# A different order on four engines at the start of the expert tiles: the one-hot multiply, two exponentials and three shared down parts

### What is the reference?

```python
x = hidden_states.reshape(-1, h)              # 2048 x 128
logits = x @ gate_w
top_v, top_i = jax.lax.top_k(logits, K)       # K = 2 of E = 8
top_p = jax.nn.softmax(top_v, axis=-1)
combine = jnp.zeros((T, E)).at[arange(T)[:, None], top_i].add(top_p)
g = jnp.einsum('th,ehi->tei', x, Wg)          # I = 352
u = jnp.einsum('th,ehi->tei', x, Wu)
d = jnp.einsum('tei,eih->teh', silu(g) * u, Wd)
expert_out = jnp.einsum('te,teh->th', combine, d)
shared = silu(x @ Sg) * (x @ Su) @ Sd         # Sg, Su: 128 x 176
return expert_out + shared
...
x = x + _L0_ffn_ref(_L0_cond_ref(...), ...)
x = x + _L1_ffn_ref(_L1_cond_ref(...), ...)   # behind the part shown here
```

### What does the change do?

GpSimd multiplies ohhi between its second and third shared product. ScalarE takes the two exponentials ahead of silus 4 and 5. Of the shared down parts only part 0 stays ahead of tile 0; part 1 goes ahead of tile 1's gate and up products, part 2 ahead of tile 2's and part 3 behind them. VectorE's products 6 and 7 move behind tile 0's hidden product, and its four groups of small routing operations behind the tiles 2 to 5 in place of 0 to 3.

```diff
--- before.py
+++ after.py
@@ -485,12 +485,16 @@
                 r = shared_rows[n % 2]
                 nc.gpsimd.tensor_tensor(sact[r, n // 2, n % 2], sgl[r, n % 2], sul[r, n % 2], ALU.mult).then_inc(s_sact, 1)
 
-            for n in range(4):
-                shared_product(n)
-            pool.wait_ge(s_sact, 4)
+            shared_product(0)
+            shared_product(1)
+            pool.wait_ge(s_sact, 2)
             pool.wait_ge(s_onehot, 1)
             nc.gpsimd.tensor_tensor(ohhi[:], ohhi[:], token_h[:].rearrange("p k t -> p (k t)").unsqueeze(1).broadcast_to(
                 [P, SLOT_TILES, 2 * NT]), ALU.mult).then_inc(s_ohx, 1)
+            pool.wait_ge(s_ohx, 1)
+            shared_product(2)
+            shared_product(3)
+            pool.wait_ge(s_sact, 4)
             pool.wait_ge(s_h0st, 16 * NB)
             pool.wait_ge(s_slots, 1)
             for j in range(SLOT_TILES):
@@ -656,18 +660,17 @@
                     else:
                         nc.scalar.activation(sul[64:64 + FB, 1], bank[rest][64:64 + FB, :], ACT.Copy).then_inc(s_ssu, 1)
 
-            for n in range(6):
+            for n in range(4):
                 shared_silu(n)
             act.wait_ge(s_cd, 1)
             nc.scalar.activation(ce[:], cd[:], ACT.Exp).then_inc(s_ce, 1)
             act.wait_ge(s_dlt, 1)
             nc.scalar.activation(edl[:], dlt[:], ACT.Exp).then_inc(s_edl, 1)
             nc.scalar.activation(warm[:], cbias[:], ACT.Silu)
-            shared_silu(6)
-            shared_silu(7)
+            for n in range(4, 8):
+                shared_silu(n)
             act.wait_ge(s_h0st, 16 * NB)
             shared_down_copy(0)
-            shared_down_copy(1)
 
             def silu(j, r, ring):
                 act.wait_ge(s_G, j + 1)
@@ -682,11 +685,12 @@
                 nc.scalar.activation(hidT[:, r], bank[4 + r][:, 0:3 * P], ACT.Copy).then_inc(s_he, 1)
 
             silu(0, 0, False)
+            shared_down_copy(1)
+            silu(1, 1, False)
+            hidT_copy(0, 0, False)
             shared_down_copy(2)
-            silu(1, 1, False)
+            silu(2, 0, True)
             shared_down_copy(3)
-            hidT_copy(0, 0, False)
-            silu(2, 0, True)
             hidT_copy(1, 1, False)
             silu(3, 1, True)
             hidT_copy(2, 0, True)
@@ -1021,7 +1025,6 @@
             pe.wait_ge(s_sh, 32)
             pe.wait_ge(s_slots, 1)
             shared_down(0)
-            shared_down(1)
 
 
             def turn_x(j, r4, ring, gathers):
@@ -1069,19 +1072,25 @@
             experts = [expert_of(0)]
             for j in range(SLOT_TILES + 3):
                 if j == 1:
-                    shared_down(2)
+                    shared_down(1)
+                    pe.wait_ge(s_ssl, 2 * NB - 1)
+                if j == 3:
                     pe.wait_ge(s_ssl, 2 * NB)
                     pe.wait_ge(s_sactv, NB)
-                if j == 2:
-                    shared_down(3)
-                if j == 3:
+                    down(0, 0, False, experts[0])
                     pe.wait_ge(s_sde, NB)
                 if 2 <= j < SLOT_TILES + 2:
                     turn_hid(j - 2, j % 2, j >= 4)
-                if j >= 3:
-                    down(j - 3, (j - 3) % 2, j >= 4, experts[j - 3])
+                if j >= 4:
+                    down(j - 3, (j - 3) % 2, True, experts[j - 3])
+                if j == 2:
+                    shared_down(2)
                 if j < SLOT_TILES:
                     gate_up(j, j % 2, j >= 2, experts[j])
+                if j == 1:
+                    pe.wait_ge(s_sactv, NB - 1)
+                if j == 2:
+                    shared_down(3)
                 if j + 1 < SLOT_TILES:
                     turn_x(j + 1, (j + 1) % 4, True, (j + 1) // 4 + 1)
                     experts.append(expert_of(j + 1))
@@ -1543,8 +1552,6 @@
                 v.tensor_copy(ysb[:, r4], bank[down_bank(j)][:, 0:P]).then_inc(s_ye, 1)
 
             row_softmax()
-            shared_product(6)
-            shared_product(7)
 
             def b1_by_w2(e, c):
 
@@ -1560,17 +1567,23 @@
 
             dve.wait_ge(s_hpad, 1)
             xgT_copy(0, 0, False)
-            for j in range(4):
-                xgT_copy(j + 1, (j + 1) % 2, j >= 1)
+            xgT_copy(1, 1, False)
+            hidden(0, 0, False)
+            shared_product(6)
+            shared_product(7)
+            for j in range(1, 6):
+                xgT_copy(j + 1, (j + 1) % 2, True)
                 hidden(j, j % 2, j >= 2)
                 if j >= 2:
                     y_copy(j - 2, j - 2, None)
-
-                (row_first_expert, row_second_expert, row_weights, token_weights)[j]()
-            for j in range(4, 6):
-                xgT_copy(j + 1, (j + 1) % 2, True)
-                hidden(j, j % 2, True)
-                y_copy(j - 2, j - 2, None)
+                if j == 2:
+                    row_first_expert()
+                if j == 3:
+                    row_second_expert()
+                if j == 4:
+                    row_weights()
+                if j == 5:
+                    token_weights()
             dve.wait_ge(s_fold, 64)
             with dve.Fori(1, ROUNDS - 1) as jj:
                 for u in range(4):
```

### Where does the old version spend its time?

The page is one execution under the profiler, slowest core; times in us unless marked ns, Lnnn a source line. Parts: engine busy times, 40 slices in busy tenths (PEclk is TensorE's granted clock), DMA queues, the critical chain, the costliest instruction groups (busy, mean ns, idle before and its releaser), DMA issues.

```text
span 368.8 us, 8659 instructions
## 1 busy us (share of the span) xinstructions
PE 331.5 (90%) x2789; PEld 268.2 (73%) x2795; DVE 244.7 (66%) x628; ACT 192.3 (52%) x399; POOL 175.0 (47%) x200
## 2 busy tenths in 40 slices
PE   6976979999999999989999999999998988899800
PEld 3852658777777777979999999999866866654300
DVE  2279046566666665458878878877649796459995
ACT  1247213344444445537878788788567454267810
POOL 1608445344444420471877878765155260046780
PEclk9989689999999999999999999999999999999965
DMA  7992098522222230145536536532830000000013
GB/s 215 357 391 72 20 380 306 184 62 59 55 63 57 54 57 28 38 124 141 152 120 181 169 105 190 156 95 92 88 29 2 6 4 0 2 0 1 1 32 82
DMA packets 24930, 38.44 MB, mean 104 GB/s; under 512 B 4168, under 2 KB 17872, under 8 KB 24256
## 3 DMA queue, kind: packets, MB, share of 16 engines
q1 hardware_dynamic: 22080, 33.06, 30.0%
q0 software_dynamic: 2272, 4.66, 4.9%
q10 hardware_dynamic: 544, 0.26, 0.3%
HBM read 32.26 MB, written 5.70 MB: 103 GB/s over the span
## 4 chain that ended last, share of the span: by engine, by line
PE 77%; DVE 12%; POOL 3%; ACT 3%; issue 2%; DMA 1%; SPq 1%; DVEq 0%; POOLq 0%; ACTq 0%
PE bank L1058 7%; PE bank L1041 7%; PE bank L1122 7%; PE bank L1042 6%; PE bank L1123 6%; PE bank L1124 6%; PE bank L1050 3%; DVE xs L1799 3%; PE bank L1140 3%; PE bank L1309 3%; PE bank L1142 3%; PE bank L1143 3%; PE bank L1191 2%; PE bank L1093 2%; DVE xs L1812 2%
## 5 line engine op out<-in xcount | busy, mean ns | idle before, releaser
L499 POOL DMA_INDIRECT xg<-h_rows,slot_tok x39 | 37.1, 951 | 50.7 <-PE bank L1031 45.5
L1122 PE MATMUL bank<-x1T_hi,w_hi 128*128 128x256 f32 x192 | 55.3, 288 | 1.1 <-DVE x1T_lo L1618 1.0
L1123 PE MATMUL bank<-x1T_lo,w_hi 128*128 128x256 f32 x192 | 54.3, 283 | 0.0
L1124 PE MATMUL bank<-x1T_hi,w_lo 128*128 128x256 f32 x192 | 54.3, 283 | 0.0
L1630 DVE TENSOR_TENSOR hb_lo<-bank,hb_hi 128x512 fp32r<-128x512 f32 x48 | 33.2, 691 | 22.2 <-ACT hb_hi L745 20.7
L676 ACT ACTIVATE prod<-bank 128x352 f32<-128x352 f32 x39 | 18.1, 464 | 54.5 <-PE bank L1042 54.5
L513 POOL DMA_INDIRECT yg<-y_rows,pos_u x32 | 33.5, 1048 | 25.9 <-DMA y_rows<-ysb 17.2
L745 ACT ACTIVATE hb_hi<-bank 128x512 fp32r<-128x512 f32 x48 | 28.7, 599 | 23.9 <-DVE bank L1648 15.0
L1122 PEld LDWEIGHTS bank<-x1T_hi,w_hi 128*128 128x128 f32 x192 | 36.7, 191 | 2.0 <-issue 1.5
L1123 PEld LDWEIGHTS bank<-x1T_lo,w_hi 128*128 128x128 f32 x192 | 36.8, 192 | 0.0
L1124 PEld LDWEIGHTS bank<-x1T_hi,w_lo 128*128 128x128 f32 x192 | 36.8, 191 | 0.0
(11 more groups left out here) (300 smaller groups left out, 780.3 us busy)
## 6 DMA issues: line engine op xcount, KB each, us to landing
wk<-in_wexp SPq DMA_DIRECT2D x16, 512.0 KB, 4.7
w12in<-in_w SPq DMA_DIRECT2D x2, 2048.0 KB
wk<-in_wexp SPq DMA_DIRECT2D x16, 256.0 KB, 2.9
wgu<-in_wgu SPq DMA_DIRECT2D x1, 2816.0 KB, 10.8
y_rows<-ysb SPq DMA_DIRECT2D x39, 64.0 KB
wd<-in_wd SPq DMA_DIRECT2D x1, 1536.0 KB, 14.0
xT<-in_xT SPq DMA_DIRECT2D x1, 1024.0 KB, 6.0
h_rows<-h0r SPq DMA_DIRECT2D x4, 256.0 KB, 7.1
```

Of the source, the lines that this page charges most:

```text
L499: nc.gpsimd.indirect_dma_start(out=xg[:, j % 4, :], out_offset=None, in_=h0_rows, in_offset=bass.IndirectOffsetOnAxis(ap=slot_tok[:, j:j + ...
L1122: mm(o, w_hi[k][:, a:a + P], x1T_hi[:, par], start=True, stop=False)
L1123: mm(o, w_hi[k][:, a:a + P], x1T_lo[:, par], start=False, stop=False)
L1124: last = mm(o, w_lo[k][:, a:a + P], x1T_hi[:, par], start=False, stop=True)
```

### What were the times without the change?

| what | value |
|---|---|
| time, median of 3 runs | 370.5 us (368.94 to 370.81) |
| the profiled execution's own time | 370.6 us |
| its span in the trace | 368.8 us |
| TensorE (PE) busy | 331.5 us, 90% of the span |
| VectorE (DVE) busy | 244.7 us, 66% |
| ScalarE (ACT) busy | 192.3 us, 52% |
| GpSimd (POOL) busy | 175.0 us, 47% |
| share of PE in the chain that ended last | 77% |

### What was expected?

The prediction took TensorE to wait on other engines where the change acts and to bound the tile pipeline afterwards. From 370.5 us, a 5.4 us lead less 0.3 us of waits gave 365.4 us, range 363.4 to 367.8.

### Faster or slower?

Slower: a run takes 0.68% more time than it did.

The kernel after took 371.75 us (median of 18 runs, 369.58 to 373.59), the kernel before 368.98 us in as many runs beside it; the ratio is 1.0068, with a 95% interval of 1.0046 to 1.009. The change made the kernel slower by 0.7%.

The account below looks back on a forecast made before the run.

Parts of the forecast that it names:

- 5.4 us of lead: At the tiles: gate products of tile 0 start 7.6 us earlier, less 2.1 us for down part 1 done later; 5.4 us stay.
- 0.3 us of waits: At the result buffers: routing rows come two tiles later, so first result stores are not earlier; 0.3 us allowed.
- what tile 3 gains should therefore reach the end: Past the change the tile pipeline is bound by TensorE, busy 15.97 of 16.00 us, so tile 3's gain shortens the whole.
- the forecast lead of 7.6 us at tile 0: Tile 0's gate products start near 44.4 us instead of 52.04, 7.6 us earlier.
- 2.1 us for the shared down part that moved behind it: Down part 1, moved behind tile 0's start, still has to be done later and takes back 2.1 us.
- forecast near 34.0: Before the slot table: GpSimd's moved one-hot multiply ends near 34.0 us, and the table is done 3.0 us earlier.
- 44.4 forecast: Start of tile 0's gate products, near 44.4 us, after waits of 1.4 us for VectorE and about 1 us for softmax and copy.
- the block of shared gate-up products behind the table would keep the full clock: Shared gate-up block after the slot table: without the gap before it, about half of 5.2 us, 2.6 us less.

### Why was the prediction wrong?

**The outcome and its main cause.** The prediction said 365.4 us, 1.4% below the first measured time of 370.5 us (a median of three runs; over 18 runs it is 368.98). Measured were 371.75 against 368.98 us, a ratio of 1.0068. The main cause of the slowdown is that a wait which was hidden before came onto TensorE's path: with the tiles earlier and the routing rows two tiles later, the first result store, which stands behind the skill loads (the weights of the experts that the routing rows choose) in the SyncE queue, lands only after the four result buffers are used up. In the kernel after, TensorE stopped for 2.2 us and ran the next products at half clock; from tile 7 to tile 9 it took 8.70 us where the kernel before took 4.58. That is 4.1 us. With the routing rows alone put back, the changed kernel took 367.41 us, a ratio of 0.996 to before; with the first four stores alone put ahead of the loads, 367.99 us, 0.9971. So taking the wait away gave back 4.3 or 3.8 us, much as the trace has it. With the late routing rows alone in the old kernel it took 373.21 us, 1.0118. So the wait is needed for the slowdown and enough for it.

Two terms of the forecast's sum failed, by about as much each. It took 5.4 us of lead and 0.3 us of waits, a gain of 5.1 us; measured was a loss of 2.8 us, 7.9 us apart. By the two kernels without the wait, the waits were 3.8 to 4.3 us and the lead 1.0 to 1.6 us.

**The step that turned the gain into a loss: "I allow 0.3 us of waits for result buffers".** The prediction had named this mechanism, stores that are not earlier while the tiles are, but did not work out its times. Before, the first store was issued at 64.85 us and the copy that needs its buffer came at 72.36 us, a distance of 7.5 us. The forecast lead of 5.4 us would take that to 2.1 us with the store unmoved, and the store's landing took 4.98 to 5.54 us in the traces that show the wait: by this sum some 3 us of wait were to be had from a subtraction, before any effect on the clock. The landing time could not be read from the page of before; the distance could have been read from its trace, and the prediction gives neither. The half clock behind the stop was not in the sum at all. With it failed the step "what tile 3 gains should therefore reach the end".

The Trainium skill, DMA: Bandwidth & Descriptors, section "Queues, rings and completion order", says that on each DMA engine descriptors are consumed in ring order, though a later one may finish its write before an earlier one. The traces agree with that order as far as they go: the store issued at 65.49 us, behind 1.5 MB issued from 62.62 us on the same queue, landed after 4.98 us, and with the first four stores issued ahead of the loads no copy waited. How much of the 4.98 us is this order, and how much the store's own time, no run here shows.

**The second term, the lead of 5.4 us at the tiles, was read against one execution.** In the first traces the forecast lead was there: gate products of tile 3 at 56.93 us instead of 62.60, 5.7 us. But two more traces of before had tile 3 at 60.45 and 60.28 us, a second one of after at 58.04. By the means, 61.1 against 57.5, the lead is 3.6 us, and the two kernels without the wait show only 1.0 to 1.6 us of it in the time (369.0 less 367.99 and 367.41). The prediction took 52.04 us for tile 0 in the old order; that execution had a half-clock stretch there (1.34 us for the gate products, 0.85 in the second and third traces), and from there to tile 3 it took 10.56 us where the other two took 8.88. The sum itself is loose by a little: the forecast lead of 7.6 us at tile 0, less 2.1 us for the shared down part that moved behind it, is 5.5 and not 5.4, and that part kept TensorE for 1.9 us (48.01 to 49.87).

The Trainium skill, TensorE: Matmul & The Clock Gate, section "What's actually happening", warns that the count of slow matmuls differs from run to run of one kernel. The traces of before agree: tile 0's gate products ran at half speed in one of three executions of the same program, and tile 3 lay up to 2.3 us apart.

**What was right, and what was half right.** The slot table began at 34.03 us, as forecast near 34.0, and tile 0's gate products at 45.71 us, with 44.4 forecast. That the block of shared gate-up products behind the table would keep the full clock held in two of the four traces of the new order. In the first trace of after the granted clock was 0.72 from 36 to 42 us, and with the routing rows put back it was 0.72 too:

```profile
36.00:42.00 6.00, 6.00 (x26) 3.41 (x25) 0.38 (x3) 2.22 (x4) 3.94 (x4) 0.72 0.08 22
```

In the second trace of after, and with the stores put ahead, it was 1.00 from 34 to 42 us, and the half-clock stretch came later, with 0.83 as the mean from 40 to 50 us. So with TensorE's wait ahead of the slot table cut from 3.24 us to between 0.48 and 1.32 us there was still one half-clock stretch in each of the four traces, in this block or at tile 0.

**What stays open.** In the traces of the two kernels, a mean lead of 3.6 us at tile 3 and 4.1 us lost at tiles 7 to 9 leave about half a microsecond; tiles 3 to 7 took 10.14 us in both traces of after against 9.46 in before, 0.7 us more. Together they give the 1.2 us by which the second layer's first product begins later (159.87 against 158.63 us, means of two and three traces). The medians differ by 2.8 us, more than the traces do: the traced executions of after (370.05 and 371.07 us) lie below its median and those of before (370.04 to 370.6) 1.0 to 1.6 us above theirs. The same holds for the lead without the wait: with the routing rows put back, or the stores put ahead, the second layer began 3.5 or 2.0 us earlier than the mean of before, and the traced executions were 3.8 or 2.0 us shorter (366.53 and 368.31 against a mean of 370.3 us), where the medians show 1.6 and 1.0. The granted clock goes along with this: over the whole span it was 0.949 in two of the three traced executions of before, and its median in 19 timed runs of before is 0.954. Why the traced executions of before were among the longer ones was not settled. The part behind the second layer's start varied between 208.7 and 210.4 us in the traces of these two kernels.

### What carries over to other kernels?

When a change makes a pipeline start earlier, list what the pipeline needs later, in order of time, and subtract the lead from each slack: a store that was due 7.5 us after its issue and takes 5 us to land has no slack left once the consumer comes 5 us earlier. A small store that frees a buffer should not stand behind a wait for other data and large loads in one queue. And a gain at a place where TensorE's clock changes should be read from several traces, since one execution can have a slow stretch that the next one has not.

### What did the runs show of the hardware?

The half-clock stretches at the start move between executions of one program. After nearly the same waits (3.24 to 3.63 us ahead of the slot table, 1.90 us ahead of tile 0), three traces of before gave tile 0's gate products at half speed once (1.34 us) and at full speed twice (0.85 us), and tile 3's products at 60.28, 60.45 and 62.60 us.

The part from the second layer's first product to the end took 208.7 to 211.2 us in the eight traces. In the three of before it was shorter in the one with the latest start (208.7 against 210.4 us), but the longest of all stands behind the latest start of all (161.23 us, with the late routing rows in the old kernel), so no rule follows.

A stop of 2.2 us that ended at 71 us, after more than 20 us at the full clock, was followed by about 3.7 us of products at half speed (1.36, 1.17 and 1.17 us). A small store of 64 KB, issued behind 1.5 MB of loads on one queue, landed after 4.98, 5.12 and 5.54 us in three traces.
